# Float32r halves for the attention projection, and a new VectorE order with a 33rd column and counts once per body

**Trace summary.** One profiled execution on the slowest core, in us unless ns is written; L12 is line 12 of the kernel. 1 busy time (PEld: TensorE's weight loads), 2 busy tenths in 40 slices (PEclk: granted clock), 3 DMA queues, 4 the chain that ended last, 5 costly groups with the idle time before them and its releaser, 6 DMA issues.

```text
span 7015.3 us, 173867 instructions
## 1 busy us (share of the span) xinstructions
PE 5813.7 (83%) x27916; PEld 4277.5 (61%) x27917; DVE 5946.5 (85%) x12084; ACT 3310.9 (47%) x10977; POOL 4860.6 (69%) x7291
## 2 busy tenths in 40 slices
PE   0589898888579898898757898998864999999998
PEld 0366666665546666666445666666644777777776
DVE  7689999998669999899767999999977888888888
ACT  0155555556125555555513555555541444444444
POOL 1788888783288888788048887888603777777775
PEclk8789999999689999999959999999985999999999
DMA  2211111111011111111001111111201111111111
GB/s 84 64 34 37 36 36 39 34 36 16 6 39 36 36 36 39 34 36 36 7 16 38 36 39 33 37 36 36 34 0 32 34 34 35 34 34 33 34 35 29
DMA packets 214546, 237.88 MB, mean 34 GB/s; under 512 B 72925, under 2 KB 195902, under 8 KB 213950
## 3 DMA queue, kind: packets, MB, share of 16 engines
q1 hardware_dynamic: 93630, 163.53, 7.7%
q0 software_dynamic: 120704, 72.40, 6.7%
HBM read 222.44 MB, written 13.20 MB: 34 GB/s over the span
## 4 chain that ended last, share of the span: by engine, by line
PE 43%; issue 17%; DVE 16%; DVEq 9%; POOL 9%; DMA 3%; POOLq 1%; ACT 1%; ACTq 0%; SPq 0%
PE psum L673 16%; PE psum L658 12%; PE psum L804 3%; PE psum L660 3%; POOL xg L558 3%; DVEq L1232 3%; PE psum L646 2%; POOL xg L503 2%; PE psum L818 2%; DMA xg<-table,idx 2%; DVE u L1198 2%; DVE acc L1239 2%; DVEq L1028 1%; DVE xs L1573 1%; PE psum L649 1%
## 5 line engine op out<-in xcount | busy, mean ns | idle before, releaser
L503 POOL DMA_INDIRECT xg<-table,idx x2808 | 2885.2, 1028 | 712.3 <-PE psum L649 250.7
L658 PE MATMUL psum<-wz,xt 128*128 x5928 | 1823.3, 401 | 49.8 <-ACT xt L929 49.7
L673 PE MATMUL psum<-px,oh 128*128 128x272 f32 x5616 | 1643.6, 417 | 255.9 <-DVE acc L1239 240.7
L673 PEld LDWEIGHTS psum<-px,oh 128*128 128x128 f32 x5616 | 961.0, 191 | 650.0 <-DVE acc L1239 433.8
L658 PEld LDWEIGHTS psum<-wz,xt 128*128 128x128 f32 x5928 | 1001.5, 197 | 406.9 <-issue 65.4
L1198 DVE SCALAR_TENSOR_TENSOR u<-psum,atts 128x512 f32<-128x512 f32 x1482 | 1012.3, 683 | 220.1 <-PE psum L660 219.4
L558 POOL DMA_INDIRECT xg<-table,idx x936 | 902.2, 964 | 394.0 <-issue 219.6
L1206 DVE TENSOR_REDUCE lr<-u 128x16 f32<-128x512 f32 x1482 | 1012.3, 685 | 107.7 <-DVE u L1198 58.9
L1225 DVE TENSOR_TENSOR px<-xs,pg 128x528 f32 (+1 forms) x1404 | 991.0, 706 | 80.1 <-PE psum L673 40.2
L858 ACT ACTIVATE dist<-iota_f,ndloc 128x128 f32<-128x128 f32 x2808 | 974.3, 394 | 95.0 <-PE psum L673 72.1
L876 ACT COPY lin<-psum 128x16 f32<-128x16 f32 x1482 | 254.7, 172 | 1284.2 <-DVE u L1198 1283.4
(11 more groups left out here) (273 smaller groups left out, 7330.2 us busy)
## 6 DMA issues: line engine op xcount, KB each, us to landing
dr<-dlocs SPq DMA_DIRECT2D x468, 192.0 KB
xg<-table,idx POOLq DMA_INDIRECT x3744, 2.4
at<-w_rows SPq DMA_DIRECT2D x156, 192.0 KB, 3.1
fl<-flags SPq DMA_DIRECT2D x30, 576.2 KB
flags<-fl SPq DMA_DIRECT2D x10, 576.2 KB, 3.2
table<-xn SPq DMA_DIRECT2D x3, 784.0 KB, 3.8
xp<-keys SPq DMA_DIRECT2D x5, 385.0 KB, 4.4
u<-keys SPq DMA_DIRECT2D x5, 385.0 KB, 4.4
```

Source lines behind the costliest of these rows:

```text
L503: nc.gpsimd.indirect_dma_start(out=xg[:, s % S6, t, 96:128], out_offset=None, in_=table, in_offset=bass.IndirectOffsetOnAxis(ap=idx[:, s, ...
L658: pe.matmul(out_z, xt[:, r, e * P:(e + 1) * P], wz[:, bass.ds(l, 1), :].rearrange("p o z -> p (o z)"), start=True, stop=False)
L673: last = pe.matmul(agg_ps(r), oh[:, s % 3, e, :], px[:, s % 3, e, :], start=(e == 0), stop=(e == 1))
```

**Old kernel.**

- median time: 7016.35 us (7012.04 to 7020.23, 3 runs)
- profiled execution, its span: 7015.3 us
- VectorE (DVE) busy: 5946.5 us, 85%
- TensorE (PE) busy: 5813.7 us, 83%
- GpSimd (POOL) busy: 4860.6 us, 69%
- ScalarE (ACT) busy: 3310.9 us, 47%
- chain that ended last: PE 43%, issue 17%, DVE 16%, DVEq 9%, POOL 9%
- gathers of the attention layers: from 219.2 to 5058.3 us of the span

**Computes.**

```python
def gatv2_layer(x, Wl, bl, Wr, br, att, bias, src, dst, n):
    xl = (x @ Wl + bl).reshape(n, H, C)
    xr = (x @ Wr + br).reshape(n, H, C)
    e = jax.nn.leaky_relu(xl[src] + xr[dst], NEG_SLOPE)
    logits = jnp.einsum('ehc,hc->eh', e, att)
    m = jax.ops.segment_max(logits, dst, num_segments=n)
    m = jnp.where(jnp.isfinite(m), m, 0.0)
    p = jnp.exp(logits - jax.lax.stop_gradient(m)[dst])
    denom = jax.ops.segment_sum(p, dst, num_segments=n)
    alpha = p / (denom[dst] + 1e-16)
    out = jax.ops.segment_sum(xl[src] * alpha[:, :, None], dst, num_segments=n)
    return out.mean(axis=1) + bias
```

**Modification.** TensorE's float32 projection becomes two products in float32r, with the weights cut into a high and a low part. For that the node rows are cut as well: the table in DRAM holds high part, low part and the whole row side by side (96 numbers a node instead of 32), the gather brings all three, and the destination rows are expanded by two bf16 products of 64 columns instead of one of 96. On VectorE the order within a step is new: `weighted` comes first, then `weigh_rows`, `over_channels`, `add_sums` and the one-hot of a later step. ScalarE puts the linear part into a 33rd column of `u`, so `over_channels` sums it along and writes the logits itself; `logits` is gone. Counts for waits are computed once per body (`pin`), and the block numbers of a body are loaded with one register load (`blocks_from`). The message passing layer changes only in how it reads the block numbers.

```diff
-        table = dram("table", (P * BLOCKS, C))
+        table = dram("table", (P * BLOCKS, 3 * C))
...
-        x3 = sb("x3", [P, NB, 3 * C], BF16)
+        x4 = sb("x4", [P, NB, 2, 2 * C], BF16)
-        brow = sb("brow", [1, NSP], I32)
+        brow = sb("brow", [1, (NBODIES + 2) * 8], I32)
...
-        wz = sb("wz", [P, LAYERS, ZW])
+        wz_hi = sb("wz_hi", [P, LAYERS, ZW])
+        wz_lo = sb("wz_lo", [P, LAYERS, ZW])
...
-        xg = sb("xg", [P, S6, 2, P])
+        xg = sb("xg", [P, S6, 2, P + C])
-        u = sb("u", [P, 2, 2, HC])
-        lr = sb("lr", [P, 2, J, 2, H])
-        lin = sb("lin", [P, 2, J, 2, H])
+        u = sb("u", [P, 2, 2, H, C1])
+        u_flat = u[:].rearrange("p a b h c -> p (a b h c)")[:, 0:4 * HC]
...
+        def blocks_from(engine, t, j, n):
+            regs = [engine.alloc_register(f"block{next(names)}") for _ in range(n)]
+            engine.load(regs, brow[0:1, t * 8 + j:t * 8 + j + n] if isinstance(t, int) else brow[0:1, bass.ds(t * 8 + j, n)])
+            return [engine.snap(r, donate=True, min_val=0, max_val=BLOCKS - 1) for r in regs]
...
             with sp.Fori(0, LAYERS) as l:
-                sp.wait_ge(x_new, l + 1)
-                sp.dma_start(table.rearrange("(p b) c -> p b c", p=P), xn[:, 0:BLOCKS, :]).then_inc(tab_new, 16)
+                sp.wait_ge(hl_new, l + 1)
...
-                nc.gpsimd.tensor_copy(to, xg[:, s, :, 96:128]).then_inc(xs_done, 1)
+                nc.gpsimd.tensor_copy(to, xg[:, s, :, P:P + C]).then_inc(xs_done, 1)
...
-                            out=xg[:, s % S6, t, 96:128], out_offset=None, in_=table,
+                            out=xg[:, s % S6, t, 2 * C:5 * C], out_offset=None, in_=table,
...
+            def front(zk, mk, s, gathered, b):
                 r = s % 2
-                pe.wait_ge(gat[s], 32 * t + 32)
-                pe.wait_ge(xt_done, AHEAD + l * ZS + k - 1)
+                pe.wait_ge(gat[s], gathered + 32)
+                pe.wait_ge(xt_done, AHEAD + zk - 1)
                 for e in range(2):
-                    pe.transpose(xt_ps(r)[:, e * P:(e + 1) * P], xg[:, s, e, :], ident[:])
-                b = pe.value_load(brow[0:1, bass.ds(k, 1)], min_val=0, max_val=BLOCKS - 1)
-                pe.wait_ge(oht_done, AHEAD + l * NS + k + 1)
-                pe.matmul(xt_ps(r)[0:96, 0:PAIR], x3[:, bass.ds(b, 1), :].rearrange("p o c -> p (o c)"),
-                          oht[:, s, :], start=True, stop=True).then_inc(front_done, 1)
-            def zed(l, n, r):
-                pe.wait_ge(xt_done, AHEAD + l * ZS + n + 1)
-                pe.wait_ge(lin_done, AHEAD + l * ZS + n - 1)
+                    pe.transpose(xt_ps(r)[:, e * P:(e + 1) * P], xg[:, s, e, 0:P], ident[:])
+                if isinstance(b, tuple):
+                    b = blocks_from(pe, b[0], b[1], 1)[0]
+                pe.wait_ge(oht_done, AHEAD + mk + 1)
+                for part in range(2):
+                    last = pe.matmul(xt_ps(r)[0:2 * C, 0:PAIR], x4[:, bass.ds(b, 1), part, :].rearrange("p o c -> p (o c)"),
+                                     oht[:, s, :], start=(part == 0), stop=(part == 1))
+                last.then_inc(front_done, 1)
+            def zed(l, zn, r):
+                pe.wait_ge(xt_done, AHEAD + zn + 1)
+                pe.wait_ge(lin_done, AHEAD + zn - 1)
                 for e in range(2):
                     out_z = z_ps(r)[:, e, :]
-                    pe.matmul(out_z, xt[:, r, e * P:(e + 1) * P], wz[:, bass.ds(l, 1), :].rearrange("p o z -> p (o z)"),
+                    rows = xt[:, r, e * P:(e + 1) * P].bitcast(F32R)
+                    pe.matmul(out_z, rows, wz_hi[:, bass.ds(l, 1), :].rearrange("p o z -> p (o z)").bitcast(F32R),
                               start=True, stop=False)
+                    pe.matmul(out_z, rows, wz_lo[:, bass.ds(l, 1), :].rearrange("p o z -> p (o z)").bitcast(F32R),
+                              start=False, stop=False)
                     last = pe.matmul(out_z, ones_b[:], bz[:, bass.ds(l, 1), :].rearrange("p o z -> p (o z)"),
                                      start=False, stop=True)
                 last.then_inc(z_done, 1)
...
             def pe_body(l, g, i, a, b, ends_group):
                 k0 = (g * BODIES + i) * S6
-                t = l * NBODIES + g * BODIES + i
+                gathered = pin(pe, (l * NBODIES + g * BODIES + i) * 32)
+                z0 = pin(pe, l * ZS + k0)
+                m0 = pin(pe, l * NS + k0)
+                added = pin(pe, l * AGGS + g - 1 + k0 - GS)
+                fronts = min(S6, S6 - 4 if ends_group else S6) if a else 0
+                at_blocks = blocks_from(pe, g * BODIES + i + 1, 0, fronts) if fronts else None
                 for s in range(S6):
-                    if a and (s + 4 < S6 or not ends_group):
-                        front(l, k0 + s + 4, (s + 4) % S6, t + (s + 4) // S6)
+                    if s < fronts:
+                        front(z0 + (s + 4), m0 + (s + 4), (s + 4) % S6, gathered + 32 * ((s + 4) // S6), at_blocks[s])
                     if b:
-                        aggregate(l, g - 1, k0 - GS + s, s)
+                        aggregate(m0 + (s - GS), added + s, s)
                     if a and (s + 2 < S6 or not ends_group):
-                        zed(l, k0 + s + 2, s % 2)
+                        zed(l, z0 + (s + 2), s % 2)
...
-            def keep(l, g, i, k, s):
+            def keep(zk, s):
                 r = s % 2
-                act.wait_ge(front_done, AHEAD + l * ZS + k + 1)
-                act.wait_ge(z_done, AHEAD + l * ZS + k - 1)
-                op.copy(xt[:, r, :], xt_ps(r)[:, 0:PAIR]).then_inc(xt_done, 1)
-            def linear(l, n, r, q, c, j):
-                if j == 0:
-                    act.wait_ge(l_done, AHEAD + l * QS + q - 1)
-                act.wait_ge(u_done, AHEAD + l * ZS + n + 1)
-                op.copy(lin[:, c, j], z_ps(r, HC, ZW)).then_inc(lin_done, 1)
...
             def act_body(l, g, i, a, b, ends_group, ends_b=None):
-                k0 = (g * BODIES + i) * S6
+                k0 = pin(act, (g * BODIES + i) * S6)
+                z0 = pin(act, l * ZS + k0)
+                m0 = pin(act, l * NS + k0 - GS)
                 for s in range(S6):
+                    if a:
+                        linear(z0 + s, s % 2)
                     if b and (s + 1 < S6 or not (ends_group if ends_b is None else ends_b)):
-                        weights_of(l, g - 1, i, s + 1)
-                    if a:
-                        linear(l, k0 + s, s % 2, (g * BODIES + i) * 2 + s // J, s // J, s % J)
+                        weights_of(m0 + (s + 1), k0 + (s + 1 - GS), i, s + 1)
                     if a and (s + 3 < S6 or not ends_group):
-                        keep(l, g, i, k0 + s + 3, s + 3)
+                        keep(z0 + (s + 3), s + 3)
...
-                op.copy(xw[:, r, :, 0:C], xn[:, pair, :])
-                op.copy(xw[:, r, :, 96:128], xn[:, pair, :]).then_inc(xw_done, 1)
+                twice = xw[:, r].rearrange("p e (q t c) -> p t e q c", q=2, t=2)
+                op.copy(twice[:, 0], hn[:, pair, :].unsqueeze(2).to_broadcast([P, 2, 2, C]))
+                op.copy(twice[:, 1], x_lo[:, pair, :].unsqueeze(2).to_broadcast([P, 2, 2, C])).then_inc(xw_done, 1)
-                op.copy(xt[:, r, :], xt_ps(r)[:, 0:PAIR]).then_inc(xt_done, 1)
+                op.copy(xt[:, r, :].bitcast(F32R), xt_ps(r)[:, 0:PAIR]).then_inc(xt_done, 1)
...
-            for w, parts in ((wz[:], P), (bsum.rearrange("p (l z) -> p l z", l=LAYERS), 96)):
+            for w, parts in ((wz_raw, P), (bsum.rearrange("p (l z) -> p l z", l=LAYERS), 96)):
+            seq(op.tensor_copy(wz_hi[:].bitcast(F32R), wz_raw))
+            seq(op.tensor_tensor(wz_lo[:].bitcast(F32R), wz_raw, wz_hi[:], ALU.subtract))
...
-            def one_hot_t(l, g, i, k, s):
-                v.wait_ge(drl[s // 3 % 2], 16 * (l * NBODIES + g * BODIES + i + s // S6) + 16)
-                v.wait_ge(front_done, AHEAD + l * ZS + k + 1 - S6)
+            def one_hot_t(loaded, zk, s):
+                v.wait_ge(drl[s // 3 % 2], loaded + 16 * (s // S6) + 16)
+                v.wait_ge(front_done, AHEAD + zk + 1 - S6)
                 op.tensor_scalar(oht[:, s % S6, :], dr[:, s % S6, :], iota_p[:, 0:1], None, ALU.is_equal).then_inc(oht_done, 1)
-            def weighted(l, n, r):
-                v.wait_ge(z_done, AHEAD + l * ZS + n + 1)
-                v.wait_ge(r_done, AHEAD + l * ZS + n - 1)
+            def weighted(l, zn, r):
+                v.wait_ge(z_done, AHEAD + zn + 1)
+                v.wait_ge(r_done, AHEAD + zn - 1)
                 op.scalar_tensor_tensor(
-                    u[:, r], z_ps(r, 0, HC), 0.0,
-                    atts[:, bass.ds(l, 1), :].to_broadcast([P, 2, HC]), ALU.max, ALU.mult).then_inc(u_done, 1)
-            def over_channels(l, n, r, q, c, j):
-                if j == 0:
-                    v.wait_ge(l_done, AHEAD + l * QS + q - 1)
-                v.wait_ge(u_done, AHEAD + l * ZS + n + 1)
```

(132 more changed lines are left out.)

107 lines of the change are left out of this document (56 added, 51 removed).

**Estimate beforehand.** The prediction took GpSimd's own pace, 136 us a group, as the limit on the gain: 7016 - 190 (grouped steps) - 60 (self loops, aggregate-only steps) + 75 (table writes), about 6840 us, leaned to 6825 us, range 6690 to 6930 us.

**Outcome.** New time over old: 0.9842, so faster.

The changed kernel takes 6908.5 us (median of 4 runs, 6894.4 to 6910.5) against 7016.2 us: a ratio of 0.9842, 95% interval 0.9828 to 0.9856. The profiled execution spans 6907.5 us, so 107.8 us less than before.

A forecast was written before the change was run, and what follows sets the result against it.

The forecast's parts named there:

- Faster, with GpSimd as the new limit: Whole kernel: TensorE and VectorE get faster, GpSimd is not relieved and limits the gain; 0.91 for faster.
- 15.9 us in the forecast: VectorE's body of six steps in the grouped steps: from 16.90 to about 15.9 us, 8 us off a group.
- A floor of 136 us a group for GpSimd: Grouped steps: GpSimd keeps 2.84 us a step, 136 us per 48 steps against 147; at most 250.7 us can go.
- 190 us off the grouped steps: Grouped steps of the attention layers: 190 us saved, out of at most 250.7 us of GpSimd's waiting for TensorE.
- a GpSimd slowed by the busier VectorE: Losing case: table writes of 80 us a layer, GpSimd returns at most half its waits; about 7060 us, 0.05 for slower.
- TensorE saves 0.5 us a step with float32r: TensorE's projection: 802 ns become 566, about 0.5 us a step for both halves; TensorE falls under 2.4 us.
- The table in pieces, 60 to 90 us: Before each layer's first gather: three table writes in 128-byte pieces cost 20 to 30 us a layer, 60 to 90 in all.
- Self loops and steps that only aggregate, 60 us: Outside the grouped steps: the same products and loads shorten, 60 us saved.
- The last 15 us, for small gaps of GpSimd: Final adjustment from about 6840 to 6825 us, as GpSimd may also gain some of its small gaps.

**Why the prediction was right in direction and too large in size.**

**The main cause.** Before the change TensorE and VectorE set the pace of the attention layers: when only GpSimd was relieved in the old kernel (one operand of VectorE's product of rows and weights read from PSUM), GpSimd's instructions became shorter by 139.7 us and the kernel by 39.4 us only. The change makes TensorE and VectorE faster, and the pace passes to GpSimd, which issues the gathers and is not relieved. The gain ends there: GpSimd's waits for TensorE fall from 250.7 to 78.7 us, which is 172.0 us, but its own instructions become longer by 98.9 us (gathers 2885.2 to 2918.3 us, and the copies below, before and after).

```profile
L492 POOL COPY xs<-xg 128x64 f32 (+1 forms) x1404 | 368.0, 262 | 26.1 <-DMA xg<-table,idx 17.9
L484 POOL COPY idx<-srci 128x2 int32 (+1 forms) x1410 | 292.9, 208 | 49.3 <-DVEq L1389 40.2
```

```profile
L508 POOL COPY xs<-xg 128x64 f32 (+1 forms) x1404 | 379.8, 271 | 19.7 <-DMA xg<-table,idx 11.2
L500 POOL COPY idx<-srci 128x2 int32 (+1 forms) x1410 | 346.9, 246 | 49.4 <-DVEq L1395 40.4
```

What is left, 73 us, is nearly all of the 79.2 us by which the stretches from the first to the last gather of each layer got shorter (4258.8 to 4179.6 us in all).

**Faster, with GpSimd as the new limit: right.** The forecast was that TensorE and VectorE get faster and that GpSimd then limits a group of 48 steps. When GpSimd no longer copies the row numbers in each step (0.25 us in the mean), with nothing else touched, the changed kernel goes from 6908.5 to 6738.0 us, which it could not do if another engine set the pace. VectorE came out faster than forecast: with its product's weights in PSUM, so that GpSimd holds it up less, six of its additions to `acc` take 14.5 us (median), against 16.9 us before and 15.9 us in the forecast. That is six steps of TensorE at 2.41 us, so VectorE's own bound may lie lower still.

**A floor of 136 us a group for GpSimd: the step that failed.** The forecast took GpSimd's pace before the change, 2.84 us a step, as what it would keep, and so a group at 139 us or below and 190 us off the grouped steps. The groups came to 144.2 us and 79 us. GpSimd's pace is not its own: VectorE's product of rows and weights, both read from SBUF, holds up what GpSimd starts while it runs. The changed kernel's timeline (start us, us, engine) has it for a gather and for a copy of two row numbers, and last the two undisturbed:

```profile
1049.88 0.70 DVE L1248 TENSOR_TENSOR px<-xs,pg 128x528 f32 x1
...
1050.09 1.34 POOL L519 DMA_INDIRECT xg<-table,idx  x1 [0.16 <-POOL idx L500]
...
1052.72 0.70 DVE L1248 TENSOR_TENSOR px<-xs,pg 128x528 f32 x1
1052.82 0.64 POOL L500 COPY idx<-srci 128x2 int32 x1
...
1056.00 0.19 POOL L500 COPY idx<-srci 128x2 int32 x1
...
1056.35 0.98 POOL L519 DMA_INDIRECT xg<-table,idx  x1 [0.16 <-POOL idx L500]
```

The copy that began at 1052.82 us ends at 1053.46, just after the product does (1053.42). The Trainium skill, page "SBUF — State Buffer", section "Who interferes with whom", states this for the copy: a VectorE instruction with two SBUF inputs contends with a GpSimd instruction that reads SBUF, and whichever starts second is blocked until the first is done. The trace agrees: 0.64 us in place of 0.19. With the product's weights read from PSUM, in an instruction of the same shape and nearly the same length (692 for 702 ns), the gathers fell from 1039 to 990 ns, the copies of row numbers from 246 to 196 ns, the group to 136.1 us, and the kernel to 6692.3 us. So a group of 136 us was within reach, and the collisions kept the kernel 8 us a group above it. That this is the very 136 us of the forecast is in part chance, as the forecast's 2.84 us a step held collisions of their own (gathers of 1030 ns).

Why the collisions cost more than before is a matter of when GpSimd's instructions start. The product itself did not get longer (706 and 702 ns), and with 32 numbers a row in place of 96 the changed kernel took 6915.6 us and its gathers 1040 ns, so the wider rows are not the reason. Of the 2808 gathers of a trace, 288 start while the product runs before the change and 354 after it; these take 1354 and 1386 ns in the mean, and the median of all others is 981 ns both times. Above that median they cost 107 and 143 us, and these 36 us cover the 33.1 us by which the gathers grew. With the float32 product put back, the rest of the change kept and a product of 704 ns, only 22 gathers start while it runs, and the mean of all 2808 is 991 ns. For the copies of row numbers the same count gives 367 of 246 ns before and 253 of 371 ns after, which is 25 of the 54.0 us by which they grew; the rest was not separated.

The forecast had named a GpSimd slowed by the busier VectorE, but only as part of a loss, beside table writes of 80 us a layer. The slowing came, and the table writes did not cost that much.

**TensorE saves 0.5 us a step with float32r: somewhat too much.** The forecast took record durations, 802 ns of a float32 product against 566 of two float32r products. Records of matmuls overlap (in the second fence below the projection of 1064.19 us starts before the aggregation of 1063.38 us, 1.18 us long, has ended); what counts is from start to start. With the float32 product put back and the rest of the change kept, TensorE's aggregations lie 2.79 us apart; in the changed kernel, where it is not held up, 2.41 us:

```profile
1056.17 1.19 PE L692 MATMUL psum<-px,oh 128*128 128x272 f32 x4
...
1057.19 0.61 PE L678 MATMUL psum<-wz_hi,xt 128*128 x2
...
1058.31 0.38 PE L662 MATMUL psum<-ident,xg 128*128 128x128 f32 x2
...
1058.96 1.18 PE L692 MATMUL psum<-px,oh 128*128 128x272 f32 x4
```

```profile
1063.38 1.18 PE L694 MATMUL psum<-px,oh 128*128 128x272 f32 x4
...
1064.19 0.48 PE L678 MATMUL psum<-wz_hi,xt 128*128 x1
...
1065.14 0.38 PE L662 MATMUL psum<-ident,xg 128*128 128x128 f32 x2
...
1065.79 1.18 PE L694 MATMUL psum<-px,oh 128*128 128x272 f32 x4
```

That is 0.38 us a step. From the start of the projections to the next transposes it is 1.12 us with float32 and 0.95 us with float32r (0.17 us), and the first projection starts 1.02 and 0.81 us after the aggregation (0.21 us). The step of 2.41 us is near the forecast of under 2.4 us.

**What either part does alone: not in the forecast.** It expected both engines to get faster and did not ask what one of them would bring without the other. With float32r taken back the changed kernel took 7085.1 us, 69 us more than before; with float32r alone in the old kernel 7071.2 us, 57 us more; together they take 108 us off. Each part alone leaves the other engine's limit in place: with float32r taken back TensorE's steps are 2.79 us, and with float32r alone six of VectorE's additions take 17.0 us (median), against 16.9 us before. And each pays for the additions of the change, of which the three table writes put the first gathers off by 27.3 and 27.7 us in all.

**The table in pieces, 60 to 90 us: too dear.** The three writes put off the first gather by 3.3, 12.4 and 12.1 us, 27.8 us in all. **Self loops and steps that only aggregate, 60 us: right in size**, with 54.7 us between the last gather of a layer and the next table. That stretch also holds the normalisation and the cutting of the node rows, and its parts were not separated; with the float32 product put back it takes 871.2 us in all, as before the change.

**Luck.** The grouped steps gave 111 us less than forecast and the table cost 47 us less, so two errors of opposite sign took part of each other away. The last 15 us, for small gaps of GpSimd, did not come: between the first and last gathers its idle time without a named releaser went from 211.6 to 221.5 us.

**What to carry to other kernels.**

When two engines are tied and a third is 5 to 10% behind, price a relief of the two by the third one's pace, and ask what the third one's instructions collide with: its pace under the old schedule is not a constant. In this kernel VectorE's product of two SBUF operands costs time to the gathers and copies that GpSimd starts while it runs (1386 ns a gather in place of 981); once GpSimd sets the pace, look for an operand that can come from PSUM. Here that was tried only with the weights left out of the computation, so a kernel that keeps its results and this gain is still to be written. Take the saving of matmuls from start to start, not from their durations, and test the two halves of a joint change alone before adding them up.

**What the runs showed of the hardware.**

A gather that GpSimd starts while VectorE's product of two SBUF tensors runs is held up like a copy: 1.34 us in place of 0.98 in the timeline above, 1386 against 981 ns over the trace of the changed kernel. With one operand of the product in PSUM, 615 gathers start while it runs and take 983 ns. And a wait of TensorE for a gather cost more than the wait: after 2.16 us of it the granted clock fell to its lower level (1.2 of 2.4 GHz) for part of the second window below, and the next aggregation took 2.18 us in place of 1.18. The windows of the changed kernel (busy us of TensorE, granted clock, DMA share, GB/s):

```profile
1040.00:1055.00 15.00, 12.99 (x73) 1.00 0.25 58
1056.00:1060.50 4.50, 4.23 (x16) 0.62 0.35 120
1060.50:1068.00 7.50, 7.50 (x45) 1.00 0.24 59
```

```profile
1056.27 0.44 PE L662 MATMUL psum<-ident,xg 128*128 128x128 f32 x2 [2.16 <-DMA xg<-table,idx]
...
1056.99 2.18 PE L694 MATMUL psum<-px,oh 128*128 128x272 f32 x4
```

Over the span the mean granted clock went from 0.922 before the change to 0.902 after it; what that cost was not separated.
